# Eight consecutive tokens in each partition: loads of x and stores of attention pairs with longer rows

### What does this kernel compute?

```python
def attention(x):                       # x: (2, 1024, 256), 16 heads of 16
    q = x @ Wqk + bqk
    k = x @ Wqk + bqk
    v = silu(x @ Wv + bv)
    u = silu(x @ Wu + bu)
    q, kh, vh = elu(heads(q)), elu(heads(k)), heads(v)
    kv = einsum('bhnd,bhne->bhde', kh, vh)
    out = einsum('bhnd,bhde->bhne', q, kv)
    return (u * layernorm(out, ln_g, ln_b)) @ Wo + bo

def experts(x):                         # 8 experts, hidden 512, top 2
    weights, index = top_k(softmax(x @ gate_w.T), 2)
    weights = weights / weights.sum(-1)
    y[e] = (silu(x @ w1[e].T) * (x @ w3[e].T)) @ w2[e].T
    return sum over the two chosen e of weights * y[e]

xn = layernorm(x)
return x + attention(xn) + experts(xn)
```

### What was edited?

Partition p now holds tokens 8 p to 8 p + 7 of each batch, and tile t of a batch holds the t-th token of every partition. A partition's row of x in a load is then 4 KB (first and second part) or 8 KB (third part), where it was a 1 KB row for each tile; the two tokens of an attention pair lie side by side in `out`, 2 KB in one piece where they were two pieces of 1 KB. The parts hold 4, 4 and 8 tiles. The token numbers that are stored with the rows follow the new order; routing, slots and the rest of the work stay as they are.

```diff
-XM = CH + (TT - CH) // 2
+XM = TB
...
-        x_tiles = x.rearrange("(t p) d -> p t d", p=P)
-        out_pairs = out[0:TOKENS, :].rearrange("(i j p) d -> p i j d", j=2, p=P)
+        x_tiles = x.rearrange("(b p t) d -> p b t d", b=BATCHES, p=P)
+        out_pairs = out[0:TOKENS, :].rearrange("(b p i j) d -> b i p j d", b=BATCHES, p=P, j=2)
...
-            sp.dma_start(view(area, 0, [CH, D]), x_tiles[:, 0:CH, :]).then_inc(x_first, 16)
+            sp.dma_start(view(area, 0, [CH, D]), x_tiles[:, 0, 0:CH, :]).then_inc(x_first, 16)
             sp.dma_start(qv_bias[:], bias_rows[0:2 * D].partition_broadcast(2)).then_inc(qv_bias_loaded, 16)
-            sp.dma_start(view(area, CH * D, [XM - CH, D]), x_tiles[:, CH:XM, :]).then_inc(x_mid, 16)
-            sp.dma_start(view(area, XM * D, [TT - XM, D]), x_tiles[:, XM:TT, :]).then_inc(x_last, 16)
+            sp.dma_start(view(area, CH * D, [XM - CH, D]), x_tiles[:, 0, CH:XM, :]).then_inc(x_mid, 16)
+            sp.dma_start(view(area, XM * D, [TT - XM, D]), x_tiles[:, 1, :, :]).then_inc(x_last, 16)
...
-            g.iota(xrow[:, :, D:D + 1].bitcast(I32), pattern=[[P, TT], [0, 1]], base=0,
-                   channel_multiplier=1).then_inc(pool_const, 1)
+            g.iota(xrow[:, :, D:D + 1].bitcast(I32).rearrange("p (b t) c -> p b t c", b=BATCHES),
+                   pattern=[[TOKENS // BATCHES, BATCHES], [1, TB], [0, 1]], base=0, channel_multiplier=TB).then_inc(pool_const, 1)
...
-                    g.dma_start(out_pairs[:, p, :, :], fin(p).rearrange("p (j d) -> p j d", d=D),
+                    g.dma_start(out_pairs[p // (NP // BATCHES), p % (NP // BATCHES)], fin(p).rearrange("p (j d) -> p j d", d=D),
                                 accum_op=ALU.add).then_inc(fin_added, 16)
```

### What did one profiled run look like?

The page is one execution under the profiler, slowest core; times in us unless marked ns, Lnnn a source line. Parts: engine busy times, 40 slices in busy tenths (PEclk is TensorE's granted clock), DMA queues, the critical chain, the costliest instruction groups (busy, mean ns, idle before and its releaser), DMA issues.

```text
span 310.1 us, 5880 instructions
## 1 busy us (share of the span) xinstructions
PE 239.5 (77%) x1656; PEld 148.0 (48%) x1656; DVE 181.7 (59%) x433; ACT 156.4 (50%) x288; POOL 149.1 (48%) x128
## 2 busy tenths in 40 slices
PE   0328999497950029999999999999999999899730
PEld 0118457155640004566766656657665455455420
DVE  3898999939990004867768585867674333323200
ACT  2876956994890003546364645454464344343300
POOL 6374458888987710062432244425450465045561
PEclk9999799879995559999999999999999999999955
DMA  6999941569842235595887978799999899969763
GB/s 200 412 423 427 426 199 61 145 136 306 236 105 104 102 84 112 99 145 80 141 100 112 149 117 130 120 136 128 114 133 125 137 121 145 158 119 142 103 68 34
DMA packets 90001, 49.11 MB, mean 158 GB/s; under 512 B 78098, under 2 KB 87314, under 8 KB 88788
## 3 DMA queue, kind: packets, MB, share of 16 engines
q1 hardware_dynamic: 80020, 33.36, 49.7%
q0 software_dynamic: 9952, 15.38, 28.9%
HBM read 18.01 MB, written 15.38 MB: 108 GB/s over the span
## 4 chain that ended last, share of the span: by engine, by line
PE 50%; POOL 18%; DMA 12%; DVE 9%; issue 7%; POOLq 2%; SPq 0%; ACT 0%; DVEq 0%
PE bank L1114 31%; POOL slots L411 17%; PE bank L1127 13%; DMA regions<-slots 8%; PE bank L1165 3%; DMA area<-x 3%; DVE kT L689 2%; PE bank L1142 2%; POOLq L432 1%; PE bank L1154 1%; DVE area L812 1%; DMA slots<-xrow,slot 1%; DVE wa L695 1%; DVE stats L677 1%; DVE xT L704 1%
## 5 line engine op out<-in xcount | busy, mean ns | idle before, releaser
L1114 PE MATMUL bank<-regions 128*128 x468 | 108.8, 383 | 26.6 <-DMA regions<-slots 24.5
L441 POOL DMA_INDIRECT out<-xrow x39 | 62.3, 1597 | 111.4 <-issue 59.1
L1114 PEld LDWEIGHTS bank<-regions 128*128 128x128 f16 x468 | 44.3, 99 | 77.7 <-issue 31.9
L917 DVE SCALAR_TENSOR_TENSOR regions<-bank,regions 128x512 f32<-128x512 f32 x39 | 27.0, 692 | 63.9 <-PE bank L1114 63.4
L1127 PE MATMUL bank<-regions 128*128 x468 | 58.7, 276 | 4.1 <-DMA regions<-regions 4.1
L1127 PEld LDWEIGHTS bank<-regions 128*128 128x128 f16 x468 | 45.8, 99 | 17.4 <-issue 5.8
L596 ACT ACTIVATE regions<-regions 128x512 f16<-128x512 f32 x39 | 24.6, 630 | 56.8 <-DVE regions L917 54.9
L591 ACT ACTIVATE regions<-bank 128x512 f32<-128x512 f32 x39 | 23.3, 597 | 51.4 <-PE bank L1114 51.1
L411 POOL DMA_INDIRECT slots<-xrow,slot x32 | 42.3, 1322 | 12.8 <-issue 9.4
L922 DVE TENSOR_TENSOR regions<-regions 128x512 f16<-128x512 f32 x39 | 26.9, 690 | 22.0 <-ACT regions L596 22.0
L1035 PE MATMUL bank<-wa,xT 128*128 128x512 f16 x96 | 26.3, 415 | 0.0
(11 more groups left out here) (142 smaller groups left out, 292.6 us busy)
## 6 DMA issues: line engine op xcount, KB each, us to landing
regions<-wexp SPq DMA_DIRECT2D x8, 1536.0 KB, 20.9
out<-xT POOLq DMA_DIRECT2D x8, 256.0 KB, 6.9
area<-x SPq DMA_DIRECT2D x2, 768.0 KB, 8.0
regions<-wattn SPq DMA_DIRECT2D x1, 1032.0 KB, 11.1
out<-padrow POOLq DMA_DIRECT2D x1, 896.0 KB
regions<-slots SPq DMA_TRANSPOSE x39, 3.7
regions<-regions SPq DMA_TRANSPOSE x39
xrow<-slots SPq DMA_DIRECT2D x39, 1.0 KB, 2.5
```

Source lines behind the costliest of these rows:

```text
L441: g.indirect_dma_start(out, bass.IndirectOffsetOnAxis(ap=meta[:, t, 0:1].bitcast(I32), axis=0), ysb[t % RING], None, compute_op=ALU.add).t ...
L917: v.scalar_tensor_tensor(h32[t % 2], ps_b[t % 2][:], 1.0 / SCALE, s32[t % 2], ALU.mult, ALU.mult).then_inc(h_ready, 1)
L1114: last = mm(bank_[:], xg[t % 4][:, KD * d + k, :], w16[:, bass.ds(e, 1), w, at:at + I].rearrange("p a c -> p (a c)"), start=(k == 0 and n ...
```

### How fast was the old version?

| what | value |
|---|---|
| median of the timed runs (lowest to highest) | 312.75 us (311.27 to 316.74) |
| the profiled execution | span 310.1 us |
| TensorE matmuls, busy | 239.5 us (77%) |
| VectorE, ScalarE, GpSimd, busy | 181.7, 156.4, 149.1 us |
| chain that ended last | TensorE 50%, GpSimd 18%, DMA 12%, VectorE 9% |
| loads of x, issue to landing | 512 KB 3.6 us; two parts of 768 KB 8.0 us (median) |
| adds of attention pairs, issue to landing | 8 of 256 KB, 6.9 us (median) |
| expert adds, issue to landing | 39, 4.0 us (median) |

### Faster or slower?

Run time went up by 0.86%.

| what | before | after |
|---|---|---|
| median of 20 runs | 312.82 us | 311.5 us |
| ratio, after to before | | 1.0086 (1.0045 to 1.0127) |
| last part of x there | 11.39 us | 11.01 us |
| VectorE ends its statistics | 13.45 us | 13.72 us |
| pair adds, issue to landing (median) | 6.9 us | 6.5 us |

The ratio says 0.9% slower and the medians of all runs say 0.4% faster; that is because the runs of the kernel before spread from 306 to 318 us and the ratio keeps only the fastest group of each kernel. (Two runs of the kernel before, of 631 and 1356 us, and one of the changed kernel, of 357 us, stand outside these spreads; the medians hold them.) Timed once more beside the kernel before, the changed kernel took 312.38 us and the other 309.77 us. What can be said is: no gain was shown, and a loss of up to about one per cent is likely.

A forecast was written before the change was run, and what follows sets the result against it. The prediction took VectorE's wait for x to bound the start and TensorE the long middle, with pair adds beside it. About 1.1 us from the start plus 0.3 us from pair adds gave 311.4 us, range 308.8 to 314.8.

The forecast's parts named there:

- gain expected at the start: Start of the kernel: x arrives sooner, so VectorE's statistics end earlier; about 1.1 us, carried to the end.
- The prediction's sum: Whole kernel: about 1.1 us from the start plus 0.3 us from the pair adds, giving 311.4 us.
- At the start VectorE waits for x, and the last part will be there near 9 us.: Start: VectorE idles until 11.39 us for the last part; 2.1 MB at 420 GB/s take 5 us, so near 9 us.
- Twelve statistics then run without a wait and end 0.7 us earlier.: VectorE at the start: twelve statistics of 0.34 us run from 8.65 to about 12.8 us instead of 13.45.
- strongest way to the other side: Last part still at 11.39 us, eight statistics behind it 0.7 us more, expert adds 1 to 2 us: 315 us; no separate chance.
- The first part lands 0.4 us earlier.: Start: x's first part, awaited until 4.41 us, lands some 0.4 us earlier and moves the chain before 8.65 us.
- TensorE is the limit in the long middle, so shorter pair adds give little.: Long middle: TensorE limits, with pair adds of 6.9 us beside it; shorter ones free GpSimd and transposing loads, 0.3 us.
- Tokens spread eight rows apart cost the expert adds 1 to 2 us in the tail.: Tail, within the case for 315 us: the new token spread costs the expert adds another 1 to 2 us; no separate chance.
- The time is 311.4 us, 1.4 us less.: Whole kernel: forecast of 311.4 us, range 308.8 to 314.8, with 0.88 for within 2%.
- both terms of the sum: About 1.1 us from x's earlier arrival at the start, and 0.3 us from pair adds freeing GpSimd and transposing loads.

### Why was the prediction wrong?

The main cause of the measured outcome is that the new token order costs, in the stretch where attention pairs are added, about as much as the longer rows give back, while the gain expected at the start did not come. The prediction's sum had no term for the cost of the order. With the eight tokens of a partition taken in reverse, which leaves the new order but keeps every row at 1 KB, the kernel was 4.7 us slower by the mean of its runs (plus or minus 1.9; 316.7 beside 311.8 us in median). The same order without the pair adds took 307.4 us, beside 308.0 us for the old order without them, so the order costs only when pairs are added. The order and the new part sizes with rows of 1 KB took 316.3 us, and with the long rows, that is the whole change, 312.4 us, beside 309.8 us for the kernel before: the long rows gave back 3.8 us by the means (plus or minus 1.8). The net is a loss of some 0.6% to 0.9% by the ratios, with the medians of the first comparison (311.5 after, 312.8 before) not showing even that.

Two things are not settled by these runs. The part sizes alone, in the old order, were slower by 1.6 us (plus or minus 3.1) and by 1.8 us (plus or minus 1.7), about as much as the whole change with its 2.3 us (plus or minus 1.7), so the net loss may be theirs. And whether the order costs in the pair adds themselves, or in the expert adds that GpSimd has to catch up with behind them, was not run apart.

- **"At the start VectorE waits for x, and the last part will be there near 9 us."** The wait was read rightly; the term was mis-sized, and it is the first step that failed. I divided 2.1 MB by 420 GB/s. The rate did rise, from 288 to 363 GB/s between 5.8 and 8.5 us, but the last part was complete at 11.01 us where it had been 11.39 us: 0.38 us earlier, not 2.4. With all weight loads held back it was complete at 10.62 us. So sharing with the weights costs 0.3 to 0.4 us by these single traces, and the rest is x's own tail: in that run the sixteen DMA engines were busy to 0.33 from 8.5 to 9.5 us, to 0.17 up to 10.2 us, and then to nothing before the signal came. This reads as a few engines that finish late, and a total divided by a rate does not see them. Why these engines are late was not tried.
- **"Twelve statistics then run without a wait and end 0.7 us earlier."** They ended at 13.72 us, 0.27 us later than before, because eight of them, 2.71 us, stood behind the last part. The mechanism was named in the prediction as its strongest way to the other side; there the part was still to come at 11.39 us.
- **"The first part lands 0.4 us earlier."** It landed later: at 4.74 and 5.24 us in two traces of the changed kernel, at 5.12 us with the weights held back, and at 5.34 to 5.41 us in three traces with the same order and rows of 1 KB, beside 4.3 to 4.5 us in five traces with the old order. It belongs to the order. In the changed kernel it did not reach the slot stores: the first began at 41.5 us before and at 41.7 and 41.6 us after.
- **"TensorE is the limit in the long middle, so shorter pair adds give little."** This step failed, and it is the one behind the effects of several microseconds. The reading rested on TensorE's waits, which were indeed short. But the end is not set on TensorE alone: GpSimd adds 39 expert tiles one after another and stops four times for two pair adds, some 9 to 12 us each time. Up to the first stop it follows each tile closely, after 2.5 us at the ninth add. The second add after the last stop began 20.1 and 16.5 us after its tile was ready in two traces of the kernel before, and 6.5 us after it without pair adds. With the pair adds left out the kernel took 308.0 us, 3.4 us less by the means (plus or minus 1.0) and 0.4% less by the ratio (0 to 0.8%), and its ten runs spread over 1.7 us where 23 of the kernel before spread over 10. The last expert add began 3.8 and 2.9 us after its tile was ready in the kernel before, 8.9 and 9.2 us with the part sizes alone, 9.1 us with the order alone, 2.9 and 5.9 us in the changed kernel, and 2.9 us without pair adds.
- **What the row length does there.** A pair add took GpSimd 1.52 us with rows of 1 KB and 1.09 us with 2 KB, 3.4 us over the eight, and its median landing was 7.0 and 7.3 us with 1 KB in the new order, 6.0 to 6.5 us with 2 KB, and 6.1 to 6.9 us with 1 KB in the old order. That may be most of the 3.8 us that the long rows gave back, but it is argued, as the loads of x had the long rows too and were not run apart: the first slot store began at 42.6 us with rows of 1 KB and the new sizes, and at 41.7 and 41.6 us with the long rows. Nor do the four stops of GpSimd show it, which took 40.1, 41.5 and 36.9 us in sum with rows of 2 KB and 36.9 to 43.8 us in six traces with rows of 1 KB.
- **"Tokens spread eight rows apart cost the expert adds 1 to 2 us in the tail."** Without pair adds the order makes no difference that can be told (0.6 us in median, the other way). With them it costs several microseconds, and how much of that is in the expert adds stays open. Why the order costs there, when a pair add's landing is only some 0.5 us longer in the median and an expert add's 0.2 to 0.3 us, stays open too.
- **"The time is 311.4 us, 1.4 us less."** The median of 311.5 us comes close to it, but by accident: both terms of the sum were wrong and the ratio goes the other way. The kernel before itself ran between 306 and 318 us, and two sets of it timed side by side had a ratio of 1.0027 (0.997 to 1.0085), so a gain of 1.4 us is near what can be told apart at all.

### What carries over to other kernels?

When an engine adds results in strict order and stops in between, compare the time of its last instruction with the time its input was ready: here that lag (2.7 and 2.9 us without the stops, 2.9 to 9.2 us with them) told when that engine sets the end, while the chain of a single trace named TensorE in one run and the landings of the adds in another of the same program. A change of layout that lengthens rows also changes which addresses are touched together; run the order with short rows to see both effects, since here they nearly cancelled. Run the small side changes of an edit alone as well: here the sizes of the loads, without anything else, came out as slow as the whole change. Do not size a load's landing by bytes over rate: look at the share of DMA engines in the last microseconds before it is complete.

### What did the runs show of the hardware that was not expected?

- 2.1 MB of x, with all weight loads held back, had 1.9 MB in by 8.5 us and was complete 2.1 us later, at shares of 0.33, 0.17 and 0.00 of the engines. The Trainium skill (Perfetto Trace Analysis, "DMA Instruction — HWDGE (DVE, Sync)") says that a DMA's completion is signalled only once the writes ahead of it are done, which would fit a signal after the last movement; the run shows about 0.4 us between the two, from 10.2 to 10.62 us.
- 512 KB of x as 4 KB rows, one every 8 KB, was there at 4.74, 5.12 and 5.24 us in three traces, and at 4.30 to 4.48 us in five as 512 rows of 1 KB that lie in one block: 0.3 to 0.9 us later.
- Leaving out eight adds of 256 KB narrowed the spread of a kernel's runs from 10 us (23 runs) to 1.7 us (10 runs).
